# A fused four-layer kernel: one routed step fewer, C's rows spread by DMA, the first scan's opening reordered

### What does this kernel compute?

```python
def scan_layer(ctx, z, ...):        # both scan layers: 512 channels, 16 states
    u  = silu(conv4(in_proj(ctx)))              # causal convolution of 4 taps
    dt_low, B, C = split(x_proj @ u)            # 16 + 16 + 16 rows
    d  = softplus(dt_proj @ dt_low + b)
    state = state * exp(d * A) + (d * u) * B    # along the 512 tokens
    y  = (sum over the states of state * C + D * u) * silu(z)

def moe_layer(x):                   # 16 experts of width 352, top 4, and a shared one of 1408
    shared = (silu(x @ Wg.T) * (x @ Wu.T)) @ Wd.T * sigmoid(x @ sgate.T)
    w, ids = top_k(softmax(x @ gate.T), 4)
    return shared + sum over experts of coef_e * ffn_e(x)

x = x + scan_layer(ctx, layernorm(x))       # first scan
x = x + moe_layer(layernorm(x))
x = x + scan_layer(ctx, layernorm(x))       # second scan; depends on ctx alone up to z
x = x + ternary_ffn(layernorm(x))           # int8-like activations, ternary weights
```

### What does the change do?

1. The number of routed steps is (T * 4 + 16 * 127) // 128 = 79 in place of 80. The list of slots has 167 in place of 168, so the second scan's first entry is done ahead of the list.
2. In the third stage C's rows no longer go through TensorE. ScalarE copies the 32 rows of B and C once per batch, stores C's 16 in DRAM, and issues one DMA for each row that broadcasts it from there to 128 partitions; four buffers in place of two. B's spread moves to where C's was.
3. In the first scan four pieces of weights in place of six lie ahead of the scan, at other places of its chain; the first batch takes 17 in place of 15. The load of x moves behind the chain.
4. The first loads of the third stage are in another order.

```diff
-NSTEP = T * TOPK // P + E
+NSTEP = (T * TOPK + E * (P - 1)) // P
...
     def pe_spread_b(self, pe, b, s, n):
         pe.wait_ge(self.bu_done, s + 1)
-        if not self.alone:
-            pe.wait_ge(self.c_evac, s // 2 + 1)
         self.nc.tensor.matmul(self.pB[:], self.sel[:, ds(n, 1), :], self.bc3[:, b % self.dbl, :],
                               start=True, stop=True).then_inc(self.b_rdy, 1)
-    def pe_spread_c(self, pe, b, s, n):
-        pe.wait_ge(self.bu_done, s + 1)
-        self.nc.tensor.matmul(self.pC[:], self.sel[:, ds(n + NS, 1), :], self.bc3[:, b % self.dbl, :],
-                              start=True, stop=True).then_inc(self.c_rdy, 1)
...
-    def act_c_pair(self, act, q):
-        act.wait_ge(self.c_rdy, q + 1)
-        if q >= 2:
-            act.wait_ge(self.prod_done, R + 2 * (q - 1))
-        self.nc.scalar.copy(self.Cs[:, q % 2, :], self.pC[:]).then_inc(self.c_evac, 1)
+    def act_c_rows(self, act, b):
+        act.wait_ge(self.bc_split, 5 * b + 3)
+        if b:
+            act.wait_ge(self.cd_in, 16 * b)
+        self.nc.scalar.copy(self.low[0:2 * NS, :], self.bank_x()[0:2 * NS, :]).then_inc(self.cf_rdy, 1)
+    def act_c_store(self, act, b):
+        act.wait_ge(self.cf_rdy, b + 1)
+        act.dma_start(self.d["c_d"][b], self.low[NS:2 * NS, :]).then_inc(self.cd_in, 16)
+    def act_c_spread(self, act, b, n):
+        q = b * NS + n
+        act.wait_ge(self.cd_in, 16 * (b + 1))
+        if q >= self.NC:
+            act.wait_ge(self.prod_done, R + 2 * (q - self.NC) + 2)
+        act.dma_start(self.Cs[:, q % self.NC, :], self.d["c_d"][b, n:n + 1, :].to_broadcast([P, L]))\
+           .then_inc(self.cs_in[q % self.NC], 16)
...
-        EARLY = (6, 8, 9, 10, 19, 21)
+        EARLY = (4, 6, 12, 14)
+        FIRST = (1, 3, 5, 7, 9, 11, 14, 16, 18, 20, 21, 23, 24, 25, 26, 28, 30)
         BESIDE = (1, 3, 5, 7, 9, 11, 14, 18, 20, 21, 23, 24, 25, 26, 29)
         LAST = (1, 4, 6, 9, 11, 14, 16, 18, 20, 22, 24, 27)
...
                 for j in range(2):
                     load_piece(sp, j)
-                sp.dma_start(X[:], d["x"].rearrange("(i p) n -> p i n", p=P)).then_inc(x_in, 16)
...
                     if chunk(-1, at) is not None:
                         split_out(chunk(-1, at))
+                sp.dma_start(X[:], d["x"].rearrange("(i p) n -> p i n", p=P)).then_inc(x_in, 16)
...
         def entry(slot):
-            if slot >= NU:
-                return divmod(NE0 + slot - NU, PER)
-            e = slot * NE0 // NU
-            return divmod(e, PER) if (slot + 1) * NE0 // NU > e else (0, None)
+            return divmod(slot + 1, PER)
...
-                    if at == PRO - 1:
-                        S.act_c_pair(act, b * NS)
-                    elif half == 1 and n + 1 < NS:
-                        S.act_c_pair(act, s // 2 + 1)
+                    if at == 7:
+                        S.act_c_rows(act, b)
+                    if at == 8:
+                        S.act_c_store(act, b)
+                    if at == 9:
+                        for c in range(3):
+                            S.act_c_spread(act, b, c)
+                    if half == 1 and n + 3 < NS:
+                        S.act_c_spread(act, b, n + 3)
```

More of the change, by code:

```diff
@@ L119, in __init__ @@
         self.nc, self.l, self.d, self.dbl, self.ring = nc, l, d, dbl, ring
-        nsel = NS if alone else 2 * NS
-        self.sel = m.sb("sel", [96, nsel, P], BF16)
+        self.sel = m.sb("sel", [96, NS, P], BF16)
         self.cx = m.sb("cx", [P, 2, L])
@@ L137, in __init__ @@
         self.low = m.sb("low", [P, L])
-        self.Cs = m.sb("Cs", [P, NS if alone else 2, L])
+        self.NC = NS if alone else 4
+        self.Cs = m.sb("Cs", [P, self.NC, L])
         self.dA = m.sb("dA", [P, ring, HC, L])
@@ L154, in __init__ @@
         self.pB = m.ps("pB", [P, L])
-        self.pC = None if alone else self.pB
         self.pY = [m.ps(f"pY{k}", [P, L]) for k in range(HC)] if alone else None
@@ L178, in __init__ @@
         self.b_rdy = m.sem("b_rdy")
-        self.c_rdy = m.sem("c_rdy")
-        self.c_evac = m.sem("c_evac")
         self.cf_rdy = m.sem("cf_rdy")
         self.cd_in = m.sem("cd_in")
-        self.cs_in = [m.sem(f"cs_in{n}") for n in range(NS if alone else 0)]
+        self.cs_in = [m.sem(f"cs_in{n}") for n in range(self.NC)]
         self.exp_rdy = m.sem("exp_rdy")
@@ L210, in load @@
         d, l = self.d, self.l
-        for dst, src in [(self.ident[:], d["ident"]), (self.sel[:], d["sel"][:, 0:NS if self.alone else 2 * NS, :]),
+        for dst, src in [(self.ident[:], d["ident"]), (self.sel[:], d["sel"][:, 0:NS, :]),
                          (self.w_in[:], d[f"w_in{l}"].rearrange("(k p) n -> p k n", p=P)),
@@ L488, in pool_step @@
         else:
-            i = s // 2 % 2
-            pool.wait_ge(self.c_evac, s // 2 + 1)
+            i = s // 2 % self.NC
+            pool.wait_ge(self.cs_in[i], 16 * (s // 2 // self.NC + 1))
         self.nc.gpsimd.tensor_tensor(self.hs[:, j, :, :], self.hs[:, j, :, :],
@@ L508, in ssm_first @@
         NCH = NRC + CSH
-        EARLY = (6, 8, 9, 10, 19, 21)
+        EARLY = (4, 6, 12, 14)
+        FIRST = (1, 3, 5, 7, 9, 11, 14, 16, 18, 20, 21, 23, 24, 25, 26, 28, 30)
         BESIDE = (1, 3, 5, 7, 9, 11, 14, 18, 20, 21, 23, 24, 25, 26, 29)
         LAST = (1, 4, 6, 9, 11, 14, 16, 18, 20, 22, 24, 27)
+        PLACES = [EARLY, FIRST] + [BESIDE] * (B - 2) + [LAST]
         wst = m.sb("wst", [P, 2, WC])
@@ L555, in chunk @@
         def chunk(b, at):
-            places = EARLY if b < 0 else BESIDE if b + 1 < B else LAST
-            if at not in places:
+            if at not in PLACES[b + 1]:
                 return None
-            return (len(EARLY) + b * len(BESIDE) if b >= 0 else 0) + places.index(at)
+            return sum(len(p) for p in PLACES[:b + 1]) + PLACES[b + 1].index(at)
         def place(s):
@@ L1271, in experts_and_ssm @@
         PER = PRO + STEPS
-        NE0 = B * PER - NSTEP
         XT = (4, 7)
@@ L1293, in _ @@
             def _(sp):
-                S.load(sp)
-                S.load_ctx(sp, 0)
                 def load_shared(i):
@@ L1300, in load_shared @@
                     sp.dma_start(xg[:, i % 2, :], r["xn_d"][i * P:(i + 1) * P, :]).then_inc(sx_in[i % 2], 16)
-                for i in range(4):
-                    load_shared(i)
+                load_shared(0)
+                load_shared(1)
+                S.load_ctx(sp, 0)
+                S.load(sp)
+                load_shared(2)
+                load_shared(3)
                 Q.sp_load(sp, 0)
@@ L1451, in _ @@
                 sx_transpose(1)
+                S.pe_in(pe, 0, 0)
                 ws = {}
@@ L1458, in spread_b @@
                     def spread_b():
[L1459 to L1464, removed]
                         if at == PRO - 1:
                             pe.wait_ge(S.bc_split, 5 * (b + 1))
-                            S.pe_spread_c(pe, b, b * STEPS, 0)
+                            pe.wait_ge(S.cf_rdy, b + 1)
+                            S.pe_spread_b(pe, b, b * STEPS, 0)
                         elif half == 1 and n + 1 < NS:
-                            S.pe_spread_c(pe, b, s + 1, n + 1)
+                            S.pe_spread_b(pe, b, s + 1, n + 1)
                     if g >= 0:
@@ L1474, in _ @@
                         need = pe.value_load(r["tab"][0:1, 0, g:g + 1], min_val=1, max_val=E)
-                        spread_b()
                         if g == 0:
@@ L1482, in _ @@
                             h_transpose(g - 1)
-                    else:
-                        spread_b()
                     if -1 <= g < NSTEP - 1:
@@ L1492, in _ @@
                     if g >= 0:
-                        up(g, ws[g], need, spread_c)
+                        up(g, ws[g], need, spread_b)
                     else:
                         sh_up(slot)
-                        spread_c()
+                        spread_b()
                     if at == 5:
@@ L1560, in _ @@
                 sx_high(1)
+                S.act_conv(act, 0, 0)
                 for slot in range(NU + NSTEP):
@@ L1624, in _ @@
                 for j in range(2):
-                    act.wait_ge(y_st[j], 16 * NSTEP // 2)
+                    act.wait_ge(y_st[j], 16 * ((NSTEP + 1 - j) // 2))
             @block.vector
@@ L1681, in _ @@
                 sx_low(1)
+                S.dve_conv(dve, 0, 0)
                 for slot in range(NU + NSTEP):
```

### Where does the old version spend its time?

The page is one execution under the profiler, slowest core; times in us unless marked ns, Lnnn a source line. Parts: engine busy times, 40 slices in busy tenths (PEclk is TensorE's granted clock), DMA queues, the critical chain, the costliest instruction groups (busy, mean ns, idle before and its releaser), DMA issues. The chain is left out here.

```text
span 2145.4 us, 27108 instructions
## 1 busy us (share of the span) xinstructions
PE 1639.1 (76%) x8419; PEld 929.2 (43%) x8442; DVE 1722.0 (80%) x2275; ACT 1205.2 (56%) x1863; POOL 1332.6 (62%) x646
## 2 busy tenths in 40 slices
PE   4465765766664568888888889999999999157788
PEld 1121322222224435666556655666555666023344
DVE  2999999999977645998599947888658888578876
ACT  5776766675643116666666626555465555146576
POOL 2578888788983001998089924888518888663221
PEclk7787988889995569999999999999999999579999
DMA  7537546446546122332322242434444632542200
GB/s 260 196 129 232 178 145 220 165 150 202 177 137 256 69 81 69 110 97 71 106 79 84 72 168 100 167 128 177 152 162 154 213 109 70 178 138 63 74 21 30
DMA packets 121399, 289.21 MB, mean 135 GB/s; under 512 B 22801, under 2 KB 32273, under 8 KB 117073
## 3 DMA queue, kind: packets, MB, share of 16 engines
q1 hardware_dynamic: 86800, 206.73, 28.2%
q0 software_dynamic: 11520, 37.76, 6.0%
q10 hardware_dynamic: 22944, 43.00, 5.4%
HBM read 198.97 MB, written 88.47 MB: 134 GB/s over the span
## 5 line engine op out<-in xcount | busy, mean ns | idle before, releaser
L491 POOL TENSOR_TENSOR ssm_hs<-ssm_hs,ssm_Cs 128x1024 f32<-128x1024 f32 x128 | 313.8, 2461 | 89.3 <-DVE ssm_hs L458 89.3
L491 POOL TENSOR_TENSOR moe_hs<-moe_hs,moe_Cs 128x1024 f32<-128x1024 f32 x128 | 301.6, 2356 | 56.5 <-DVE moe_hs L458 55.6
L458 DVE TENSOR_TENSOR_SCAN moe_hs<-moe_dA,moe_bu 128x1024 f32<-128x1024 f32 x128 | 292.6, 2286 | 22.7 <-ACT moe_dA L372 14.6
L481 POOL TENSOR_TENSOR moe_U<-moe_U,moe_hs 128x1024 f32<-128x1024 f32 x128 | 302.0, 2360 | 6.3
L1445 PE MATMUL moe_pgu<-all_Wreg,moe_xt 128*128 x1920 | 305.1, 313 | 0.0
L458 DVE TENSOR_TENSOR_SCAN ssm_hs<-ssm_dA,ssm_bu 128x1024 f32<-128x1024 f32 x128 | 291.7, 2279 | 0.1
L304 PE MATMUL ssm_pY<-ssm_hs,ssm_ident 128*128 128x512 f32 x512 | 273.0, 661 | 8.6 <-POOL ssm_hs L491 8.5
L1395 PE MATMUL moe_pgu<-all_Wreg 128*128 128x256 f16 x2112 | 252.4, 277 | 3.1 <-DVE moe_hsl L1647 2.8
L1395 PEld LDWEIGHTS moe_pgu<-all_Wreg 128*128 128x128 f16 x2112 | 209.9, 100 | 54.6 <-issue 11.6
L1445 PEld LDWEIGHTS moe_pgu<-all_Wreg,moe_xt 128*128 128x128 f16 x1920 | 188.0, 98 | 96.2 <-issue 2.3
L743 POOL TENSOR_TENSOR ssm_wlo<-ssm_wst,ssm_whi 128x1360 f16<-128x1360 f32 (+2 forms) x63 | 189.2, 3003 | 44.8 <-ACT ssm_wst L678 44.8
(11 more groups left out here) (274 smaller groups left out, 3298.8 us busy)
## 6 DMA issues: line engine op xcount, KB each, us to landing
ssm_wst<-in_w_all SPq DMA_DIRECT2D x51, 680.0 KB, 4.9
y_d<-moe_yo ACTq DMA_DIRECT2D x80, 256.0 KB
all_Wreg<-w_hi SPq DMA_DIRECT2D x16, 1088.0 KB
all_Wreg<-w_lo SPq DMA_DIRECT2D x16, 1088.0 KB
w_hi<-ssm_whi SPq DMA_DIRECT2D x51, 340.0 KB, 2.3
w_lo<-ssm_wlo SPq DMA_DIRECT2D x51, 340.0 KB, 3.1
ssm_Cs<-c_d SPq DMA_DIRECT2D x64, 256.0 KB, 5.3
all_Wreg<-w_sh SPq DMA_DIRECT2D x11, 768.0 KB, 9.0
```

Source lines behind the costliest of these rows:

```text
L458: self.nc.vector.tensor_tensor_scan(self.hs[:, j, :, :].rearrange("p k t -> p (k t)"), self.dA[:, q, :, :].rearrange("p k t -> p (k t)"), ...
L481: self.nc.gpsimd.tensor_tensor(Y, Y, self.hs[:, j, :, :], ALU.add).then_inc(self.acc_done, 1)
L491: self.nc.gpsimd.tensor_tensor(self.hs[:, j, :, :], self.hs[:, j, :, :], self.Cs[:, i:i + 1, :].to_broadcast([P, HC, L]), ALU.mult)\
```

### What were the times without the change?

| | before |
|---|---|
| time, median of 3 | 2147.91 us |
| profiled execution, its own time | 2147.24 us |
| its span | 2145.4 us |
| TensorE / VectorE / ScalarE / GpSimd busy | 76% / 80% / 56% / 62% |
| first scan, 73 to 560 us: VectorE / GpSimd / ScalarE busy | 474.36 / 408.00 / 329.86 us of 487 |
| second scan beside shared slots, 1055 to 1210 us: VectorE / TensorE / GpSimd busy | 139.81 / 131.09 / 124.30 us of 155 |
| spread of C's rows by matmul | 64 of 0.388 us, and 64 ScalarE copies of 0.584 us |
| first step of the first scan on VectorE | 73.06 us |

### Faster or slower?

The edit saved 1.5% of the run time.

The kernel after the change takes 2118.17 us, the median of four runs (2112.14 to 2118.84), against 2149.41 us for the kernel before in the same rounds. The ratio is 0.985, with a 95% interval of 0.9829 to 0.9872: 28 to 37 us less. The profiled execution has a span of 2116.4 us against 2145.4.

The account below looks back on a forecast made before the run. It took VectorE (97% busy) to bound scan one, TensorE the routed stage, and a loop of scan, gate, exponential the shared steps. Terms 6 + 6.3 + 7 + 1.7 = 21 us gave 2127 us, between 2112 and 2140.

Parts of the forecast that it names:

- the opening of the first scan: Opening of scan one: two weight pieces moved out of the way start it about 7 us sooner, 6 us net.
- C by DMA: Third stage: C's spreads leave TensorE, 7 us in the routed stage plus 1.7 us for stalls ahead of scans' first steps.
- the eightieth routed step: Last routed stretch: one routed step goes and counts in full, since TensorE is busy there, 6.3 us.
- the strongest way to a slower kernel: ScalarE's in-order waits for new transfers hold each of 128 scan steps 0.24 us: 30 us more, near 2157; slower 0.04.

### Why the time lies inside the range and the sum was a third too small

The change took 31 us off by the medians, and the forecast was 21. By the ratios of the runs that do one part each, the parts are: shifting the second scan's entries by one slot 12.0 us, the opening of the first scan 10.1, C by DMA 5.2, the eightieth routed step 4. They add up to 31.3 us. That they meet the whole so closely is in part chance: each is uncertain by 3 us or more, and the other order of the third stage's first loads was in none of these runs. That the time lies in the range owes something to luck as well, since the largest part was missing from the sum and another was set too high.

**The main cause was not in the sum.** The list of 168 slots lost its last one, and so every entry of the second scan moved one slot forward against the work of the experts. The prediction priced the slot alone, at 6.3 us, and took the shift for nothing. With all 80 steps kept and only the entries shifted by one, the kernel took 2132.41 us against 2145.3, a ratio of 0.9944 (0.993 to 0.9957). By its middle value this is the largest part of the gain; its 9 to 15 us overlap the opening's 6 to 14. The stage of experts and second scan went from 1030.82 us (1028.29 to 1030.82 in three traces with the old list) to 1018.20, with the same slots in it. What a slot takes depends on which two works meet in it: two shared slots in which a tile of x met the scan's delta and two table loads on ScalarE had gates 11.41 us apart, and 6.15 us apart once shifted. What the shift gains at each place is read from the two traces; that it is the shift which gains it is shown by the run.

**The step itself, forecast at 6.3 us, was near.** On the shifted list 79 steps in place of 80 gave 4 us by the ratios, whose intervals overlap, and 5.6 us within the stage. The step that is gone took 6.29 us in the trace with 80, as forecast; ahead of it, where the two kernels have the same slots, the trace with 79 was 0.7 us the longer one.

**The opening of the first scan was undersized: 7 us before what the scan gives back, 6 net.** The figure that missed is the first. The scan began 11.05 us sooner. ScalarE's copy of the projection moved from 42.40 to 33.62 us, 8.78 us: the 7.71 us that it lay behind VectorE's first look at the projection went whole, and the projection itself came 1.07 us sooner, where the prediction took off 1 for the piece put into the convolution. Of the 1.07 us, 0.85 are TensorE's own: it took 5.19 us in place of 6.04 for the projection, at a granted clock of 0.71 in place of 0.60. The other 2.3 us come behind the copy. With two pieces late in the chain, GpSimd's pass over them met VectorE's work on delta; timeline of the kernel before:

```profile
55.51 2.76 POOL L743 TENSOR_TENSOR ssm_wlo<-ssm_wst,ssm_whi 128x1360 f16<-128x1360 f32 x1 [10.31 <-ACT ssm_wst L678]
...
56.41 2.41 DVE L421 TENSOR_SCALAR ssm_tmp<-ssm_acc 128x1024 f32<-128x1024 f32 x1 [3.89 <-ACT ssm_acc L354]
...
59.06 3.65 POOL L743 TENSOR_TENSOR ssm_wlo<-ssm_wst,ssm_whi 128x1360 f16<-128x1360 f32 x1 [0.78 <-ACT ssm_wst L678]
60.00 3.79 DVE L429 TENSOR_TENSOR ssm_dlt<-ssm_dlt,ssm_acc 128x1024 f32<-128x1024 f32 x1
```

After the change no pass lies beside the same two operations:

```profile
49.66 0.69 DVE L424 TENSOR_SCALAR ssm_tmp<-ssm_acc 128x1024 f32<-128x1024 f32 x1 [1.44 <-ACT ssm_acc L344]
...
51.52 1.22 DVE L432 TENSOR_TENSOR ssm_dlt<-ssm_dlt,ssm_acc 128x1024 f32<-128x1024 f32 x1
```

From the first of them to the scan's first step the chain takes 12.35 us in place of 16.65, 4.30 less. From ScalarE's copy to it, it takes 16.04 in place of 14.01, 2.03 more, as two pieces lie there now and one did before; 2.3 us are left. The Trainium skill (SBUF — State Buffer, section on SBUF's two separate sides) says that GpSimd and a VectorE instruction in a two-port mode, or with two inputs in SBUF as the one at 60.00 us has, share a pair of ports which one holds for a whole instruction while the other is blocked. This case's trace agrees: the operation at 56.41 us ends 0.55 us behind GpSimd's pass, and the one at 60.00 us ends 1.08 us behind the next, near their own lengths. The forecast that the two moved pieces cost the scan about 1 us was right: of 11.05 us at the first step, 9.85 were left at the last. With the opening alone the kernel took 2136.74 us, ratio 0.9953 (0.9935 to 0.997).

**C by DMA was oversized: 7 us in the routed steps and 1.7 beside the shared ones, 8.7 in all.** Alone it gave 5.2 us (2.1 to 8.2). The mechanism holds: 0.22 us go from every second step, seen as steps of 6.29 and 6.51 us where all had 6.51. What failed is the size: the routed steps kept 3.5 us of the 7 in that run's trace (545.23 us from the first gate to the last, in place of 548.77), and the shared slots gave nothing. The steps had gained 2.6 us by the 46th; then TensorE waited ahead of the fourth batch's scan, its clock fell (0.72 granted from 1612 to 1618 us, where the kernel before had 1.00 at that place), and 2.5 us were gone. In the shared slots a like loss took 3.0 us. Such falls are not peculiar to C by DMA: with only the opening changed, and C by matmul, the clock fell at the fourth batch too (0.51, a step of 11.27 us in place of 8.47). Whether lighter steps make them more frequent was not shown, so the cause of the missing 3.5 us (8.7 less 5.2) stays open.

**ScalarE did not stall on the transfers**, which the prediction named as the strongest way to a slower kernel, at 0.24 us for each of the 128 scan steps. To issue one of the 64 broadcasts took ScalarE's queue 0.39 us at the median and 1.58 at most, and most routed steps during the scan became shorter. Three of them took 6.85 to 7.20 us; in the longest, TensorE waited 0.68 us for gathered rows of x, not for C; whether the broadcasts held up that gather is not shown.

### What carries over to other kernels?

Where two lists of work are paired slot by slot, what a slot costs depends on which two works meet in it, so a shift of one list by a single slot can be worth more than the slot that is removed (here 12.0 us against about 4); try shifts as a change of their own, before the work is made smaller. Price a removed wait from both ends: from the waiting engine to the start of what it holds up, and from there on for operations that get a neighbour less. A saving of TensorE's time that is cut into 0.22 us pieces can be hidden by one fall of its clock at a wait, which took 2.5 to 3 us here; look for the same fall in traces without the change before it is put down to the change.

### What did the runs show of the hardware that was not expected?

TensorE's granted clock stayed at 1.00, the level of 2.4 GHz, after a wait of 2.61 us ahead of the second batch's first conv in the kernel before. It fell to that of 1.2 GHz after a wait of 2.83 us at the same place with C by DMA. Four f32 matmuls then took 3.75 us in place of 1.95, and the slot 3.0 us more. The length of the wait alone does not tell which ends in a fall. In a kernel with only the opening changed and x loaded first, these matmuls took 3.19 us behind a wait of 2.60. At the fourth batch's start the kernel before waited 3.11 us and stayed at 1.00, while the kernel with only the opening changed waited 3.11 us too, with the same third stage, and ran at 0.51.
